# The second stack's query half over buffers that the first pass frees: cleared by GpSimd, loaded during the value tiles

**Trace summary.** One profiled execution on the slowest core, in us unless ns is written; L12 is line 12 of the kernel. 1 busy time (PEld: TensorE's weight loads), 2 busy tenths in 40 slices (PEclk: granted clock), 3 DMA queues, 4 the chain that ended last, 5 costly groups with the idle time before them and its releaser, 6 DMA issues.

```text
span 926.2 us, 15743 instructions
## 1 busy us (share of the span) xinstructions
PE 819.0 (88%) x4908; PEld 536.8 (58%) x4909; DVE 648.3 (70%) x1378; ACT 471.3 (51%) x781; POOL 537.2 (58%) x609
## 2 busy tenths in 40 slices
PE   4796999479999988998998989899988999899996
PEld 3685765244545544454544534445567878788885
DVE  6685987468898878987886956946534556456545
ACT  3452226255755655655654646565753443466641
POOL 7994222357778775888876977755140524244334
PEclk9998999879999999999999998989999999999999
DMA  6469529915333793432973201131379901233318
GB/s 225 144 190 244 193 86 198 163 57 167 122 115 82 169 182 116 132 108 63 233 177 115 75 35 41 69 102 67 106 242 240 257 22 63 87 104 103 106 41 267
DMA packets 101260, 122.87 MB, mean 133 GB/s; under 512 B 15703, under 2 KB 81818, under 8 KB 99994
## 3 DMA queue, kind: packets, MB, share of 16 engines
q1 hardware_dynamic: 97774, 113.46, 46.0%
q0 software_dynamic: 3408, 8.43, 2.6%
HBM read 57.66 MB, written 61.71 MB: 129 GB/s over the span
## 4 chain that ended last, share of the span: by engine, by line
PE 35%; issue 23%; POOL 21%; DMA 9%; DVE 6%; SPq 4%; ACT 2%; POOLq 0%; DVEq 0%; ACTq 0%
POOL qkp L971 6%; PE mx L1822 3%; PE o L1933 3%; POOL avp L1008 3%; PE st L1917 3%; DMA mraw<-wmoe 3%; POOL avp L990 2%; DMA ain<-sa 2%; PE pg L2024 2%; PE pu L2013 1%; POOL mraw L1029 1%; PE pg L2025 1%; PE pg L2026 1%; SPq L701 1%; SPq L770 1%
## 5 line engine op out<-in xcount | busy, mean ns | idle before, releaser
L1437 DVE TENSOR_REDUCE mxp<-mx 128x1 f32<-128x512 f32 (+1 forms) x468 | 287.9, 661 | 97.1 <-PE mx L1822 78.1
L1233 ACT ACTIVATE pt<-st 128x1024 f32<-128x1024 f32 (+3 forms) x320 | 274.2, 894 | 158.6 <-PE st L1917 90.0
L1822 PE MATMUL mx<-ks,qs 128*128 128x512 f32 (+3 forms) x640 | 228.0, 409 | 9.9 <-DVE mxp L1437 7.1
L1917 PE MATMUL st<-qs,ks 128*128 128x512 f32 (+3 forms) x640 | 197.4, 394 | 40.4 <-ACT pt L1233 34.1
L1822 PEld LDWEIGHTS mx<-ks,qs 128*128 128x128 f32 x640 | 114.3, 192 | 137.8 <-DVE mxp L1437 83.8
L1917 PEld LDWEIGHTS st<-qs,ks 128*128 128x128 f32 x640 | 113.9, 196 | 76.4 <-ACT pt L1233 37.5
L1933 PE MATMUL o<-pt,v 128*17 128x512 f32 (+3 forms) x1280 | 151.6, 546 | 0.0
L990 POOL TENSOR_TENSOR avp<-aexp,ain 128x256 f32<-128x256 f32 (+1 forms) x64 | 79.9, 1281 | 91.7 <-ACT aexp L1264 91.7
L971 POOL TENSOR_TENSOR qkp<-ain 128x256 f32<-128x256 f32 (+1 forms) x64 | 97.5, 1557 | 15.0 <-DMA ain<-sa 15.0
L1008 POOL TENSOR_TENSOR avp<-avp 128x128 f32<-128x128 f32 (+2 forms) x144 | 92.9, 675 | 0.0
L1096 POOL DMA_INDIRECT yrows<-xin,rows x39 | 38.3, 983 | 70.2 <-ACT xin L1316 70.2
(11 more groups left out here) (250 smaller groups left out, 1575.4 us busy)
## 6 DMA issues: line engine op xcount, KB each, us to landing
hrows<-pad SPq DMA_DIRECT2D x17, 1032.0 KB, 8.9
mraw<-wmoe SPq DMA_DIRECT2D x17, 384.0 KB, 4.2
wsp<-mhi SPq DMA_DIRECT2D x17, 384.0 KB, 6.5
wsp<-mraw SPq DMA_DIRECT2D x17, 384.0 KB, 6.6
ain<-sa SPq DMA_DIRECT2D x16, 384.0 KB, 3.1
rows<-hrows SPq DMA_DIRECT2D x39, 129.0 KB, 2.1
qs<-sq SPq DMA_DIRECT2D x18, 256.0 KB
ks<-sq SPq DMA_DIRECT2D x18, 256.0 KB
```

Source lines behind the costliest of these rows:

```text
L1233: act.activation(pt[:, s % 2, pr, :, off:CH], st[pr][:, :, off:CH], ACT.Exp).then_inc(exped, 1)
L1437: dve.tensor_reduce(mxp[:, u % 2, r, pairs[0]:pairs[-1] + 1, e, k0 // CH], bank[:, 0:w * len(pairs)].rearrange("p (s k) -> p s k", k=w), A ...
L1822: last = pe.matmul(bank[:, n * w:(n + 1) * w], qs[g % 2][:, pair, e, q0:q0 + P], ks[g % 2][:, pair, k0:k0 + w], start=n == 0, stop=not dia ...
L1917: last = pe.matmul(st[pr][:, e, off:CH], ks[g % 2][:, pr, kb * P:(kb + 1) * P], qs[g % 2][:, pr, e, c * CH + off:(c + 1) * CH], start=True ...
```

**Timings so far.**

| what | value |
|---|---|
| time, median of 3 runs | 923.96 us (922.7 to 924.9) |
| the profiled execution: its own time, its span | 927.97 us, 926.2 us |
| busy: PE, DVE, ACT, POOL | 88%, 70%, 51%, 58% |
| TensorE busy in 160 to 175, 175 to 185, 185 to 195 us | 13.52 of 15, 0.00 of 10, 5.00 of 10 us |
| granted clock in the same stretches, as a share of full speed | 1.00, 0.63, 0.52 |
| DMA from 130 to 192 us | 10.18 MB, mean 164 GB/s |
| sizes of one transfer there: clears of `qs` by queue, `qs` and `ks` loads, `ks` copy, `ain` | 256 to 640 KB (six, 2,560 KB in all), 256 KB (six each), 512 KB, 384 KB (two) |

**Computes.**

```python
xn = _layernorm(x, axis=-1)
x = x + _L0_attn_ref(xn, ...) + _L0_ffn_ref(xn, ...)

# _L0_attn_ref: among the heads of one token
A = jnp.einsum('blhd,blgd->blhg', q, k)
A = jax.nn.softmax(jnp.where(causal, A, -jnp.inf), axis=-1)
out = jnp.einsum('blhg,blgd->blhd', A, v)

# _L0_ffn_ref: among all tokens, then the experts
h = _rms(x, w_ln1)
q, k, v = h @ wq + bq, h @ wk + bk, h @ wv + bv      # q and k are rotated
attn = jax.nn.softmax(causal scores of q and k, axis=-1)
x = x + (attn @ v) @ wo
h = _rms(x, w_ln2)
probs = softmax(h @ w_router); the two best of 8 experts, and a shared one, are added to x
```

**Patch.** The buffers of the first pass are put in another order, so that the second stack's queries lie over `xn`, `crot`, `kast`, `rt1`, `rt2`, `sth` and a part of `stl`, and its keys over the rest. The copies of `xn` to DRAM go out after value tiles 0 to 3 instead of 1, 3, 5 and 7. GpSimd clears the whole query stack in eight pieces, one ahead of each of the value tiles 4 to 11, and the six zero transfers from `zb` are gone. The six query loads are issued two after each of the value tiles 12 to 14. The key stack's copy of ones and its six loads stay behind the value tiles, and the sync engine waits for neither; TensorE waits for all 13 transfers on one semaphore.

```diff
@@ -228,6 +228,7 @@
 
 AHEAD_WORK = ahead_work()
 FIRST_TILES = FIRST_COLS // P
+CLEAR_FROM = 4
 
 
 def block_program(nc, x, wproj, bqkv, wln, wo, wr, wmoe, consts, sel, out, sq, sa, sx, sn, sc, sz):
@@ -301,16 +302,17 @@
         s1 = ExitStack()
         xn = sb("xn", [P, NT, D], F32, s1)
         crot = sb("crot", [P, NT * 48], F32, s1)
+        kast = sb("kast", [P, 2, 2 * D], F32, s1)
+        rt1 = sb("rt1", [P, 3, 2 * D], F32, s1)
+        rt2 = sb("rt2", [P, 2 * D], F32, s1)
+        sth = sb("sth", [P, 2, 4, P], F32R, s1)
+        stl = sb("stl", [P, 2, 4, P], F32R, s1)
+
         bias = sb("bias", [P, 3 * D], F32, s1)
         wh = sb("wh", [P, KC, 6 * D], F32R, s1)
         wl = sb("wl", [P, KC, 6 * D], F32R, s1)
         qksb = sb("qksb", [P, 2, 2 * D], F32, s1)
         vst, aqst = qksb[:, :, 0:D], qksb[:, :, D:2 * D]
-        kast = sb("kast", [P, 2, 2 * D], F32, s1)
-        rt1 = sb("rt1", [P, 3, 2 * D], F32, s1)
-        rt2 = sb("rt2", [P, 2 * D], F32, s1)
-        sth = sb("sth", [P, 2, 4, P], F32R, s1)
-        stl = sb("stl", [P, 2, 4, P], F32R, s1)
         bst = sb("bst", [P, NT, 6], F32, s1)
         mv = sb("mv", [P, NT, 2], F32, s1)
         tmpr = sb("tmpr", [P, NT], F32, s1)
@@ -474,7 +476,7 @@
         sx_out = sem("sx_out")
         v_ones = sem("v_ones")
         q_zero = [sem(f"q_zero{i}") for i in range(2)]
-        k_ones = [sem(f"k_ones{i}") for i in range(2)]
+        k_ones = sem("k_ones")
         stk_in = [sem(f"stk_in{i}") for i in range(2)]
         stk_first = sem("stk_first")
         zb_set = sem("zb_set")
@@ -723,7 +725,7 @@
                 if t == FIRST_TILES + 2:
                     for par in range(2):
                         sp.wait_ge(sq_out[par], 32 * FIRST_TILES // 2)
-                    sp.wait_ge(k_ones[0], 1)
+                    sp.wait_ge(k_ones, 1)
                     sp.wait_ge(q_zero[0], 1)
                 if FIRST_TILES + 2 <= t < FIRST_TILES + 5:
                     for n in range(4):
@@ -740,13 +742,22 @@
                     neg_out(n)
                 elif kind == "va" and n % 2:
                     t = n // 2
+                    if t == 0:
+
+                        for par in range(2):
+                            sp.wait_ge(sa_out[par], 16 * (NT // 2))
                     aq_out(t)
-                    if t in (1, 3, 5, 7):
-                        xn_out(t // 2)
+                    if t < NCH:
+                        xn_out(t)
                     if t == 8:
                         for par in range(2):
                             sp.wait_ge(sq_out[par], 32 * (NT // 2))
                         load_stack(0, slice(FIRST_COLS + CH, T), stk_in[0])
+                    if t == CLEAR_FROM + 8:
+                        sp.wait_ge(q_zero[1], 1)
+                    if CLEAR_FROM + 8 <= t < CLEAR_FROM + 11:
+                        for part in range(2):
+                            stack_part(1, 2 * (t - CLEAR_FROM - 8) + part, slice(0, T), stk_in[1])
             for par in range(2):
                 sp.wait_ge(sa_out[par], 2 * 16 * (NT // 2))
 
@@ -763,16 +774,9 @@
             load_a(1)
             next_a = 2
 
-            zeros = zb[:, :].bitcast(F32)
-            for e, rows in ((0, slice(KROWS, P)), (1, slice(0, KROWS)), (1, slice(2 * KROWS, P))):
-                n = rows.stop - rows.start
-                for pair in range(2):
-                    sp.dma_start(qs[1][rows, pair, e, :].bitcast(F32).rearrange("p (a n) -> p a n", n=CH // 2),
-                                 zeros[rows, :].unsqueeze(1).broadcast_to([n, 2 * T // CH, CH // 2])).then_inc(q_zero[1], 16)
-            sp.dma_start(ks[1][2 * KROWS:P, :, :].bitcast(F32), ks[0][2 * KROWS:P, :, :].bitcast(F32)).then_inc(k_ones[1], 16)
-            load_stack(1, slice(0, T), stk_in[1])
-            sp.wait_ge(q_zero[1], 16 * 6)
-            sp.wait_ge(k_ones[1], 16)
+            sp.dma_start(ks[1][2 * KROWS:P, :, :].bitcast(F32), ks[0][2 * KROWS:P, :, :].bitcast(F32)).then_inc(stk_in[1], 16)
+            for part in range(STACK_PARTS // 2, STACK_PARTS):
+                stack_part(1, part, slice(0, T), stk_in[1])
 
             def load_chunk(c):
                 sp.dma_start(ctxin[:, :, :], sc[:, tiles_of(c), :]).then_inc(cx_in, 16)
@@ -944,8 +948,24 @@
                 if t == 2:
                     factors(2, slice(8, NT), NCH)
 
+            def clear_stack(part):
+
+                if part == 0:
+                    pool.wait_ge(q_lo, NT)
+                    for i in range(2):
+                        pool.wait_ge(sq_out[i], 32 * (NT // 2))
+                        pool.wait_ge(sa_out[i], 16 * (NT // 2))
+                if part == 4:
+                    pool.wait_ge(sx_out, 16 * NCH)
+                n = (part + 4) % 8
+                ins = pool.memset(qs[1][:, n // 4, n // 2 % 2, n % 2 * T // 2:(n % 2 + 1) * T // 2].bitcast(F32), 0.0)
+                if part == 7:
+                    ins.then_inc(q_zero[1], 1)
+
             pool.wait_ge(bias_in, 16)
             for t in range(NT):
+                if CLEAR_FROM <= t < CLEAR_FROM + 8:
+                    clear_stack(t - CLEAR_FROM)
                 pool.wait_ge(e_v, t + 1)
                 pool.tensor_tensor(v[:, t, :, 0:HD], vst[:, t % 2, :].rearrange("p (h d) -> p h d", h=H),
                                    bias[:, 2 * D:3 * D].rearrange("p (h d) -> p h d", h=H), ALU.add).then_inc(v_done, 1)
@@ -1338,7 +1358,7 @@
             dve.memset(zb[:, :], 0.0).then_inc(zb_set, 1)
             dve.memset(pad[:, 0:D + 1], 0.0).then_inc(zb_set, 1)
             dve.memset(pad[:, D + 1:ROW].bitcast(mybir.dt.int32), NOWHERE).then_inc(zb_set, 1)
-            dve.memset(ks[0][96:128, :, :].bitcast(F32), 1.0).then_inc(k_ones[0], 1)
+            dve.memset(ks[0][96:128, :, :].bitcast(F32), 1.0).then_inc(k_ones, 1)
             def statistics(c):
                 dve.wait_ge(x_in[c], 16)
                 for t in range(4 * c, 4 * c + 4):
@@ -1814,7 +1834,7 @@
                     pe.wait_ge(stk_first, 2 * 16 * 12)
                 if i == PIECE_END[FIRST_COLS // CH] or i > 0 and UNITS[PIECES[i - 1][0]][0] != g:
 
-                    pe.wait_ge(stk_in[g % 2], 16 * 12 if g < 2 else 16 * 25)
+                    pe.wait_ge(stk_in[g % 2], 16 * (12, 13, 25, 26)[g])
                 q0 = c * CH + r * P
                 if i >= AHEAD and len(pairs) == 1:
                     diagonal = False
```

**Forecast.** The prediction took the DMA queue to bound the hole, on the path that sets the end. It summed -16.5 - 1 + 4 = -13.5 us to 910.5 us, 8 times in 10 between 904 and 918 us.

**Effect.** New time over old: 0.9887, so faster.

The change makes the kernel faster: 914.12 us in the median (910.17 to 916.83) beside 924.43 us for the kernel before, a ratio of 0.9887 with a 95% interval from 0.9848 to 0.9927. In the later runs, made beside the experiments, it was 0.9914 (0.9883 to 0.9944). The profiled execution took 916.83 us, its span is 915.0 us, 11.2 us less than before. The forecast was 910.5 us, between 904 and 918 us.

The account below looks back on a forecast made before the run.

Parts of the forecast that it names:

- The hole: TensorE's standstill until 190.00 behind the first score unit, put down to the sync queue's backlog; nearly all 16.5 us goes.
- 1 us more for the clock: After the closed standstill, at full clock, perhaps 1 us more gained.
- The times on the way: Sync queue: the maxima should go out near 143 and the raw weights near 146.
- the forecast's 165 to 170: Maxima and raw weights both land by then, with 2.8 MB in front at 164 GB/s.
- Two transfers: Raw expert weights hold ScalarE until 188.75; the second unit's maxima, issued only at 159.99, are also awaited by TensorE.
- The price of the moved loads: Value tiles wait for their buffer to be written out, after query loads or copies of xn: 4 us in all.
- the forecast's sum: Whole kernel: -16.5 - 1 + 4 = -13.5 us.
- the mean of 164 that the forecast used: The table's DMA rate, 164 GB/s, used to time the landing of the maxima and raw weights.

**Why the prediction was right, and which term was mis-sized.**

**The hole was the DMA queue's, and it closed.** The forecast took the standstill of TensorE behind the first two score units (16.49 us; the forecast wrote "the first unit") for the work of the backlog in the sync queue: six clears and twelve loads of the second stack in front of the raw expert weights and the maxima of the next unit, the third. That is the main cause of the gain. In the kernel before, ScalarE waited 18.08 us for the raw weights; after, not at all, and from ScalarE's writing of those maxima to that unit's first exponential it takes 24.55 us (153.97 to 178.52) in place of 41.78 us (149.46 to 191.24), 17.2 us less. The forecast had 16.5 us and 1 us more for the clock: the size was right.

**The times on the way were not.** The forecast had the maxima go out near 143 us and the raw weights near 146. They went out at 154.63 and 157.81. The maxima were not there at 143: ScalarE wrote them at 149.46 even in the kernel before, and at 153.97 in the changed one, where the sync queue waited 6.0 us for them. The forecast also left out 1,032 KB of padding that the queue sends right in front of the raw weights; no run moved it. That the raw weights still landed at 167.3, within the forecast's 165 to 170, was luck in part: they were issued 12 us late and took 9.5 us in place of the 20 or so that the forecast gave them.

**Two transfers held it, not one.** The forecast named both. With only the raw weights issued ahead of the clears, ScalarE's wait vanished, but TensorE still waited 8.2 us for the maxima, until 180.22 us in place of 190.00, and the kernel took 920.8 us beside 926.2. In the profile before, TensorE's matmul row puts the standstill down to ScalarE alone; the maxima show only when one asks who waited for the line that sends them, for there the loading of the next unit's weights has its 16.8 us:

```profile
L715 SPq DMA_DIRECT2D qs<-nmr x20: 562/570/717, 98.6 to 239.4; - x20
...
  PEld st L1917: 16.8, 1
```

The maxima are four transfers of 4 KB each. With the raw weights issued first they landed some 20 us after the first was issued at 160.63, with the second stack's loads in front of them. The Trainium skill, page "DMA: Bandwidth & Descriptors", section "Queues, rings and completion order", says that each DMA engine takes the descriptors of a ring in their order; these runs agree, with 1.7 us from issue to landing for a store alone and 7.0 us for the same store behind query loads.

**It was the clears that counted.** With GpSimd's clear kept and the query loads put back behind the value tiles, 3.34 us of ScalarE's wait for the raw weights came back, of 18.08 us, and the kernel took 912.5 us, ratio 0.9881 (0.9806 to 0.9956), beside 917.1 us, 0.9914 (0.9883 to 0.9944), for the whole change on the same chip. So the half of the change that takes 2.56 MB of zeros out of the queue gave, by itself, at least what the whole change gave. It also drops a wait of the sync engine for another transfer, 1.1 us in the kernel before, which was not tested alone. The loads' move did bring the raw weights in sooner, by 8.7 us counted from the first exponential, beside 14.7 us for the clears; but past the first 3.3 us ScalarE was not yet there to use them. GpSimd wrote the zeros in eight pieces of 0.95 us in gaps that it had; no engine waited for one.

**The price of the moved loads was in the wrong place and too low.** The forecast put 4 us on value tiles that wait for their buffer to be written out. The value tiles took as long as before, 43.1 us from ScalarE's first to its last (the last tile stood idle 1.1 us longer, an earlier one 1.1 us shorter). But the last tile's store stood behind the query loads and landed 7.0 us after its issue in place of 1.7, and ScalarE, GpSimd and the sync queue enter the second pass only when all those stores have landed. From the end of the value tiles to the first exponential it took 7.8 us in place of 4.9, and from there to the maxima 11.9 us in place of 9.3, with TensorE at a granted clock of 0.50 after its wait. That is 5.5 us in place of 4; that the two lie so near is luck, since they are prices of different waits. With 1.0 us that the profiled execution was ahead before the value tiles began, which is no work of the change, the sum up to that unit is 1.0 - 5.5 + 17.2 = 12.7 us, as the traces show; the forecast's sum was 13.5.

**Why moving them by two tiles did not help.** The six loads and the stores among them fill the DMA engines for 15.5 us (share 0.94, 140 GB/s), and the three tiles that they follow take 8.5 us (from the first pair's issue at 126.27 to the last store's at 134.80). With clear and loads two tiles sooner the backlog met three tiles' stores in place of the end, with waits of 5.26, 3.90 and 2.89 us, and the second pass's first exponential came at the same time (143.50 beside 143.34 us): 914.0 us beside the change's 917.1, with intervals that overlap.

**What came of the 12.7 us.** The lead moved between 9.9 and 13.5 us over the second pass and was 11.2 us at the end; the measured medians give 10.3 and, in the later runs, 9.2 us. No lasting new wait was found behind the first units; where the lead jumps, the granted clock of the two traces differs. That the jumps are the clock's was not tested. Nor is the price of the moved loads settled in whole time: the traces show the third unit 4.2 us sooner without it, while the intervals of the two kernels overlap.

**What to carry to other kernels.**

When one queue carries bulk and small transfers in program order, count the bytes that stand in front of the small one that an engine waits for; a fill with a constant need not be in that queue at all if an engine with free gaps can write it. A wait is put down to one releaser, so before moving one late transfer, ask who waits for the others behind the same backlog. A transfer is worth moving up only as far as the engine that needs it: what lands sooner than that gains nothing. And a transfer moved to a "free" stretch is free only if the stretch lasts as long as the transfer: here 15.5 us of transfers were put into 8.5 us of tiles, and the small stores among them, on which the next stage's start hung, paid for it.

**What the runs showed of the hardware that had not been expected.**

A short wait was followed by a low clock. TensorE ended its work at 138.6 us, stood still 4.55 us, and then ran at a granted clock of 0.50, the lower of its two levels (1.2 and 2.4 GHz), from 143.0 to 148.5 us. The changed kernel run again shows the same: 4.84 us of standstill, and 0.50 in that stretch. Eight matmuls of the attention's second product:

```profile
146.70 1.91 PE L1953 MATMUL o<-pt,v 128*17 128x512 f32 x8
```

Eight of the same shape took 1.05 us at full clock in the kernel with the loads behind the value tiles, where the granted clock was 1.00 from 143.0 to 148.5 us. In the kernel before it was 0.62 in the 6 us behind the 16.49 us hole.

The bulk of the transfers did not move at one rate: with the DMA engines full in each stretch, the kernel before moved 235 GB/s while the clears ran (139 to 149 us) and 184 GB/s from 150 to 159 us, as the loads began; the changed kernel moved 140 GB/s with query loads and stores alone (126.3 to 141.8 us). These stretches mix kinds of transfer, the first one with the `ain` loads of 768 KB. For the wait of the raw weights one rate still served: their landing moved by 14.7 us for 2.56 MB of clears and by 8.7 us for 1.5 MB of loads, both about 175 GB/s, beside the mean of 164 that the forecast used.
